# Self-attentions with product and V's bias on GpSimd, and cross attention 0 with context and mix in earlier slots

## The edit

In the self-attentions the product of the transposed result with the reciprocals moves from VectorE to GpSimd, VectorE's second transpose becomes a step of its own (`final`) two slots later, and there are two `joined` buffers. V's bias is no longer added to V but by GpSimd to the divided result (a0 and a1; a2 has none), from a copy of the bias laid out for it by four loads; V itself is copied by ScalarE. V's jobs move from slots (1,2), (1,3) to (0,2), (0,3), the output's from (0,3), (1,1) to (1,1), (1,2). In x0 `context` moves from slot 2 to slot 1, ahead of the queries, and `mix` from slot 3 to slot 2, behind the keys and behind the last transpose of its entry.

```diff
@@ -124,7 +124,7 @@
 
 ATTENTION_SEMS = """exp_ready exp_done max_ready max_done mask_done pv_ready pv_free ot_done rows_ready xnT_ready
 qk_ready hi_ready split_done v_ready v_done tm_ready tm_done max_in0 max_in1 fixed_in0 fixed_in1 wo_in stack_in0 stack_in1 x_in y_in0 y_in1
-ones_ready bias_loaded kept_out stats_ready rstd_ready apply_done bias_in add_done out_ready x_done dve_link pool_link""".split()
+ones_ready recip_ready joined_ready bias_loaded kept_out stats_ready rstd_ready apply_done bias_in add_done out_ready x_done dve_link pool_link""".split()
 
 CROSS_SEMS = """ctx_in0 ctx_in1 bias_in wo_in consts_ready ctxT_ready ctxT_done k_ready k_done v_ready v_done stats_ready
 rstd_ready xn_ready bias_done rows_ready rowsT_done q_ready q_done s_ready shift_done xexp_done rs_ready p_done pT_ready
@@ -307,7 +307,7 @@
                 wv = sb(st, tag + "wv", [P, DC, D])
                 wo = sb(st, tag + "wo", [P, 2, D])
                 qk_bias = sb(st, tag + "qk_bias", [P, 4])
-                v_bias = sb(st, tag + "v_bias", [P, D])
+                v_bias = sb(st, tag + "v_bias", [P, 4, HD])
                 o_bias = sb(st, tag + "o_bias", [P, D])
                 ln_s = sb(st, tag + "ln_s", [P, DC])
                 ln_b = sb(st, tag + "ln_b", [P, DC])
@@ -324,7 +324,7 @@
                 mx = [sb(st, f"{tag}mx{i}", [4 * QT, 2, P], F16) for i in range(2)]
                 turned = sb(st, tag + "turned", [P, 2, S])
                 recip = sb(st, tag + "recip", [P, 2, S // 32])
-                joined = sb(st, tag + "joined", [P, S])
+                joined = [sb(st, f"{tag}joined{i}", [P, S]) for i in range(2)]
                 OT = sb(st, tag + "OT", [P, 2, S])
                 kept = [sb(st, f"{tag}kept{i}", [P, QT, D]) for i in range(4)] if norm_twice else None
                 Y = [sb(st, f"{tag}Y{i}", [P, QT, D]) for i in range(2)] if add_experts else None
@@ -423,11 +423,11 @@
                     for b in range(B):
                         sides = {}
                         if b + 1 < B:
-                            sides[1, 2] = ("v", b + 1, 0)
-                            sides[1, 3] = ("v", b + 1, 1)
+                            sides[0, 2] = ("v", b + 1, 0)
+                            sides[0, 3] = ("v", b + 1, 1)
                         if b:
-                            sides[0, 3] = ("out", b - 1, 0)
-                            sides[1, 1] = ("out", b - 1, 1)
+                            sides[1, 1] = ("out", b - 1, 0)
+                            sides[1, 2] = ("out", b - 1, 1)
                         if b + 2 < B:
                             sides[2, 1] = ("rows", b + 2, 0)
                             sides[2, 2] = ("rows", b + 2, 1)
@@ -457,6 +457,8 @@
                                         side(6 + g % 2, "tm", b + 1, 0)
                                 if kt == 1 and late >= 0:
                                     step("norm", late // 16, late // 4 % 4)
+                                if kt == 3 and g in (0, 2) and (b or g):
+                                    step("final", b - (g == 0), int(g == 0))
                                 for unit_of in E[1:]:
                                     unit_of()
                                 if causal and not alibi:
@@ -474,6 +476,7 @@
                     pv(B - 1, 3, 2)
                     pv(B - 1, 3, 3)
                     step("norm", B - 1, 3)
+                    step("final", B - 1, 1)
                     side(6, "out", B - 1, 0)
                     side(7, "out", B - 1, 1)
 
@@ -496,7 +499,9 @@
                         n = load(sp, wqk[:], wqk_d.rearrange("(k p) n -> p k n", p=P))
                         if qk_bias_d is not None:
                             n += load(sp, qk_bias[:], qk_bias_d)
-                            n += load(sp, v_bias[:], broadcast_rows(v_bias_d, D))
+                            for j in range(4):
+                                n += load(sp, v_bias[32 * j:32 * j + 32, :, :],
+                                          v_bias_d.rearrange("(g j c) -> j g c", g=4, j=4)[j:j + 1].broadcast_to([32, 4, HD]))
                         if o_bias_d is not None:
                             n += load(sp, o_bias[:], broadcast_rows(o_bias_d, D))
                         if ln_scale_d is not None:
@@ -581,9 +586,7 @@
                             pool.wait_ge(A["pool_link"], at["link"])
 
                         if qk_bias_d is None:
-                            nc.gpsimd.memset(qk_bias[:], 0.0)
-                            last = nc.gpsimd.memset(v_bias[:], 0.0)
-                            link(last)
+                            link(nc.gpsimd.memset(qk_bias[:], 0.0))
                         pool.sem_inc(s["const_ready"], 1)
 
                         def source(b, which):
@@ -648,6 +651,27 @@
                                         in1=o_bias[:].rearrange("p (o d) -> p o d", o=1).broadcast_to([P, QT, D]),
                                         op=ALU.add))
                                     pool.sem_inc(A["bias_in"], 1)
+                            elif kind == "norm":
+
+                                b, g = arg
+                                tt, rr, to = turned[:, g % 2, :], recip[:, g % 2, :], joined[g // 2]
+                                blocks = tt.rearrange("p (n c) -> p n c", c=32)
+                                half = to[:].rearrange("p (n c) -> p n c", c=32)[:, :, HD * (g % 2):HD * (g % 2) + HD]
+                                if g % 2 == 0 and b:
+                                    pool.wait_ge(A["ot_done"], 2 * b + g // 2 - 1)
+                                pool.wait_ge(A["recip_ready"], n)
+                                last = nc.gpsimd.tensor_tensor(
+                                    out=half, in0=blocks[:, :, 0:HD],
+                                    in1=rr.rearrange("p (n o) -> p n o", o=1).broadcast_to([P, S // 32, HD]), op=ALU.mult)
+                                if v_bias_d is not None:
+                                    if n == 1:
+                                        pool.wait_ge(A["bias_loaded"], 1)
+                                    link(last)
+                                    last = nc.gpsimd.tensor_tensor(
+                                        out=half, in0=half,
+                                        in1=v_bias[:, g, :].rearrange("p (o c) -> p o c", o=1).broadcast_to([P, S // 32, HD]),
+                                        op=ALU.add)
+                                last.then_inc(A["joined_ready"], 1)
                             elif kind == "mask":
 
                                 b, g, kt = arg
@@ -806,6 +830,14 @@
                                 to = Pt[(b * 16 + g * 4 + kt + 1) % 3]
                                 nc.scalar.activation(to[:, hs[0]:hs[-1] + 1, 0:w], unit_view(bank, len(hs), w), ACT.Exp,
                                                      scale=1.0 / math.sqrt(HD)).then_inc(A["exp_done"], 1)
+                            elif kind == "v":
+                                b, i = arg
+                                if n == 1:
+                                    act.wait_ge(A["ones_ready"], 1)
+                                act.wait_ge(A["v_ready"], n)
+                                nc.scalar.activation(V[b % 2][:, 2 * i:2 * i + 2, :, 0:HD],
+                                                     ps[:, bank, :].rearrange("p (t h d) -> p t h d", t=2, h=H), ACT.Copy)\
+                                    .then_inc(A["v_done"], 1)
                             elif kind == "rows":
                                 b, c = arg
                                 if n == 1:
@@ -890,17 +922,16 @@
                                 b, g = arg
                                 pv, tt, rr = ps[:, 6 + g % 2, :], turned[:, g % 2, :], recip[:, g % 2, :]
                                 blocks = tt.rearrange("p (n c) -> p n c", c=32)
-                                whole = joined[:].rearrange("p (n c) -> p n c", c=32)
+                                if n > 2:
+                                    dve.wait_ge(A["joined_ready"], n - 2)
                                 dve.wait_ge(A["pv_ready"], n)
                                 nc.vector.transpose(tt, pv).then_inc(A["pv_free"], 1)
                                 dve.wait_ge(A["pv_free"], n)
-                                link(nc.vector.reciprocal(rr, blocks[:, :, HD]))
-                                last = nc.vector.tensor_tensor(
-                                    whole[:, :, HD * (g % 2):HD * (g % 2) + HD], blocks[:, :, 0:HD],
-                                    rr.rearrange("p (n o) -> p n o", o=1).broadcast_to([P, S // 32, HD]), ALU.mult)
-                                if g % 2:
-                                    link(last)
-                                    nc.vector.transpose(OT[:, g // 2, :], joined[:]).then_inc(A["ot_done"], 1)
+                                nc.vector.reciprocal(rr, blocks[:, :, HD]).then_inc(A["recip_ready"], 1)
```

(24 more changed lines are left out.)

## The computation

```python
# a0 (a1 has no mask, a2 has ALiBi and no biases), per batch entry
qkv = (x @ qkv_w + qkv_b).reshape(b, s, 3, h, hd)
att = jax.nn.softmax(jnp.where(causal_mask, -jnp.inf, q @ k.T) * scale)
out = jnp.einsum('bhqk,bkhd->bqhd', att, v) @ out_w + out_b
# x0
q = (Q @ Wq + bq).reshape(B, L, H, E)
k = (K @ Wk + bk).reshape(B, S, H, E)
v = (V @ Wv + bv).reshape(B, S, H, E)
out = jnp.einsum('bhls,bshd->blhd', softmax(scale * q @ k.T), v).reshape(B, L, H * E) @ We + be
# whole
x = x + a0(layernorm(x)); x = x + x0(layernorm(x), ctx); x = x + a1_and_ffn(layernorm(x))
x = x + a2(layernorm(x)); x = x + x1(layernorm(x), ctx, side); x = x + swiglu(layernorm(x))
```

## Baseline

| | |
|---|---|
| time, median of 3 | 3180.89 us (3178.75 to 3181.65) |
| profiled execution, its time / its span | 3179.72 us / 3178.1 us |
| TensorE busy (matmul) | 2802.9 us, 88% |
| VectorE busy | 1700.6 us, 54% |
| ScalarE busy | 1041.5 us, 33% |
| GpSimd busy | 522.5 us, 16% |
| mean granted TensorE clock | 0.95 of full |

### Profiler output for the unedited kernel

The page is one execution under the profiler, slowest core; times in us unless marked ns, Lnnn a source line. Parts: engine busy times, 40 slices in busy tenths (PEclk is TensorE's granted clock), DMA queues, the critical chain, the costliest instruction groups (busy, mean ns, idle before and its releaser), DMA issues. The chain is left out here.

```text
span 3178.1 us, 39705 instructions
## 1 busy us (share of the span) xinstructions
PE 2802.9 (88%) x15460; PEld 1673.1 (53%) x15460; DVE 1700.6 (54%) x2787; ACT 1041.5 (33%) x1360; POOL 522.5 (16%) x632
## 2 busy tenths in 40 slices
PE   7999997885899889699989996899998799996999
PEld 3445444552232223366678885455554677774555
DVE  5777775766888888333101111677776355542232
ACT  2434444541555555212122221344443122221110
POOL 2223224432221110002100001201000121110000
PEclk8999998996999999799999998899999799998999
DMA  6234222101111111210065554525241000000000
GB/s 98 35 49 53 30 27 68 45 1 45 49 45 35 34 40 36 100 43 32 21 199 186 180 178 119 70 34 68 35 54 47 12 3 1 2 0 30 20 13 20
DMA packets 152148, 171.16 MB, mean 54 GB/s; under 512 B 24876, under 2 KB 138668, under 8 KB 151980
## 3 DMA queue, kind: packets, MB, share of 16 engines
q1 hardware_dynamic: 147016, 154.54, 21.4%
q0 software_dynamic: 4992, 14.69, 1.6%
HBM read 88.69 MB, written 25.17 MB: 36 GB/s over the span
## 5 line engine op out<-in xcount | busy, mean ns | idle before, releaser
L888 DVE TENSOR_REDUCE a1Mx<-ps 128x2 f32<-128x1024 f32 x256 | 306.1, 1214 | 32.1 <-PE ps L722 28.9
L807 ACT ACTIVATE a1Pt<-ps 128x1024 f32<-128x1024 f32 x256 | 257.1, 1022 | 200.8 <-PE ps L700 200.3
L888 DVE TENSOR_REDUCE a2Mx<-ps 128x4 f32<-128x512 f32 (+2 forms) x192 | 196.7, 1040 | 53.2 <-PE ps L682 53.1
L888 DVE TENSOR_REDUCE a0Mx<-ps 128x4 f32<-128x512 f32 (+2 forms) x192 | 196.9, 1041 | 51.8 <-PE ps L682 50.6
L807 ACT ACTIVATE a0Pt<-ps 128x1024 f32<-128x1024 f32 (+1 forms) x192 | 164.1, 880 | 168.1 <-PE ps L705 166.5
L807 ACT ACTIVATE a2Pt<-ps 128x1024 f32<-128x1024 f32 (+1 forms) x192 | 164.1, 880 | 162.2 <-PE ps L682 162.2
L2109 PE MATMUL ps<-e_w,e_hT 128*128 128x256 f32 x768 | 172.2, 382 | 12.3 <-ACT e_hT L2136 12.3
L2136 ACT ACTIVATE e_hT<-ps,e_b 128x256 f32<-128x256 f32 x192 | 80.5, 470 | 300.9 <-PE ps L2100 300.9
L682 PE MATMUL ps<-mask_q,identb 128*128 128x128 bf16 (+2 forms) x704 | 175.8, 250 | 0.0
L2100 PE MATMUL ps<-e_xsT,e_w 128*128 128x256 f32 x768 | 171.4, 382 | 3.0 <-DMA e_w<-L_ffn_W 3.0
L2109 PEld LDWEIGHTS ps<-e_w,e_hT 128*128 128x128 f32 x768 | 144.0, 190 | 36.7 <-ACT e_hT L2136 18.1
(11 more groups left out here) (290 smaller groups left out, 5100.5 us busy)
## 6 DMA issues: line engine op xcount, KB each, us to landing
e_w<-L_ffn_W SPq DMA_DIRECT2D x48, 1024.0 KB, 7.6
a0Q<-a0parts SPq DMA_DIRECT2D x64, 128.0 KB, 4.1
a0K<-a0parts SPq DMA_DIRECT2D x64, 128.0 KB, 5.9
a1Q<-a1parts SPq DMA_DIRECT2D x128, 64.0 KB, 2.6
a1K<-a1parts SPq DMA_DIRECT2D x128, 64.0 KB, 2.6
a2Q<-a2parts SPq DMA_DIRECT2D x64, 128.0 KB, 4.0
a2K<-a2parts SPq DMA_DIRECT2D x64, 128.0 KB, 5.8
sorted_rows<-x0zeros SPq DMA_DIRECT2D x8, 768.0 KB, 3.9
```

The lines of the kernel that those rows point to most:

```text
L807: nc.scalar.activation(to[:, hs[0]:hs[-1] + 1, 0:w], unit_view(bank, len(hs), w), ACT.Exp, scale=1.0 / math.sqrt(HD)).then_inc(A["exp_done ...
L888: nc.vector.reduce_max(cols, unit_view(bank, len(hs), w), AX.X).then_inc(A["max_done"], 1)
```

## Measured

Faster: a run takes 0.94% less time than it did.

The changed kernel takes 3146.37 us (median of 5, 3145.19 to 3160.91) where the kernel before takes 3180.89 us (3178.75 to 3183.12) beside it: a ratio of 0.9906, 95% interval 0.9882 to 0.993. It is about 34 us faster. Two of the five runs took 3156.82 and 3160.91 us, the other three 3145 to 3146 us. The profiled execution has a span of 3143.5 us, against 3178.1 us.

What follows compares the result with a forecast made beforehand. TensorE bounds the kernel, busy nearly all the time, stopped by VectorE in self-attentions and ScalarE's copies in cross attention 0. 3180.9 - 15 - 15 + 3 - 3 = about 3151; it said 3153 us, range 3136 to 3172.

Steps and rivals of the forecast that it cites:

- 15 us of gain: Cross attention 0: waits of 20.8 and 6.4 us removed, some 12 us of new waits, net 15 us.
- I count a third of the 44.8 us: 15 us: Self-attentions: TensorE's waits for banks VectorE is still reducing total 44.8 us; a third, 15 us, counted as gain.
- the work taken off VectorE lay mostly where it had slack: Self-attentions: of about 83 us of product and V copies taken off VectorE, most fell where VectorE had slack.
- The delay of some 10 us that it feared for the exponentials: Self-attentions, in the slower case (about 3190 us, chance 0.06): GpSimd's product and V's copies delay work about 10 us in all.
- the context copied a slot earlier removes the 20.8 us, the mix moved off the values the 6.4 us: Cross attention 0: both moves end the waits for ScalarE's copies, 20.8 us at the keys, 6.4 us at the values.
- only just transposed: Cross attention 0: keys wait 20.8 us for ScalarE's copy of the turned context, which has only just been transposed.
- the new waits: Cross attention 0: queries wait for a copy of about 1 us, seven times; mix closely follows the last transpose; some 12 us.
- Small terms: Self-attentions: GpSimd's detour at the stages' ends costs 3 us; the starts give about 3 us back.
- The detour over GpSimd at the stages' ends: Self-attentions, each stage's end: the detour is bare there, about +1 us each, 3 us.
- The starts: Self-attentions, stage starts: about 3 us back, as V no longer queues behind VectorE's norms.
- an estimated 500 ns each: Self-attentions: GpSimd takes 256 columns in an estimated 0.5 us by size, twice with a bias.

## Review

### Why the prediction was right in its time and wrong in its steps

The forecast was 3153 us, 3136 to 3172; 3146.37 us came. That it lay so near is luck, the sum of two errors: the self-attentions gained 41 to 46 us where 15 us were forecast, and cross attention 0 lost about 10 us where 15 us of gain were forecast.

**Main cause of the measured outcome.** In the self-attentions the product of the next entry's rows with V's weights was moved into slots (0,2) and (0,3), of an entry's 16 slots the third and fourth. Before, slot (0,2) had no such job, and right behind it, at the first scores for the maxima of slot (0,3), TensorE waited while VectorE worked off a cluster of transposes, product and statistics. With this one job (the first half of V) moved and nothing else in the kernel, the time was 3147.37 us, 33.8 us less than before, practically that of the whole change. The trace of before shows in the first self-attention (a0) a wait of 1.62 us there in five entries, and behind three of them the granted clock at 0.50 of full instead of 1.00; with the job moved these entries have no wait there, the clock stays at 1.00, and an entry takes 52.3 us instead of 54.9 to 56.8 us. Over five entries of a0 TensorE's idle time fell by 6.7 us (19.9 to 13.2 us), and the same 1802 matmuls were busy for 8.8 us less (257.8 to 249.0 us), as the granted clock rose from 0.97 to 1.00: more than half of this gain is the clock. In layer 1's self-attention (a2) the wait was 1.06 us, the clock had stayed at 1.00, and an entry takes 53.92 us instead of 55.15 us.

**The step that failed for the self-attentions: "I count a third of the 44.8 us: 15 us", all of it put down to work taken off VectorE.** The 44.8 us are TensorE's waits for VectorE's maxima in the kernel before. The prediction named the moved slots nowhere as a source. With only the slots of V's and the output's jobs moved the kernel took 3150.18 us, with the whole change of the self-attentions but the slots 3159.32 us (22 us less than before), with both 3142.02 us, cross attention 0 being as before in all three. And the waits were taken at their face value, where behind them the lower clock made matmuls of 0.85 us take 1.23 us and those of 1.94 us take 2.71 or 3.73 us. That cost is in no row of waits; it is in the busy time of TensorE, which fell from 428.2 us in a0 to 414.8 us with the changed self-attentions (part of it at the stage's start, where the clock was also low for less long). That the work taken off VectorE lay mostly where it had slack was right: with the product back on VectorE, some 50 us of its time, the kernel took 3144.84 us, 3 us more, which is within the noise. The delay of some 10 us that it feared for the exponentials did not come from V's copies: TensorE's waits for them in the second self-attention (a1) grew from 14.1 to 17.3 us, and to 16.9 us with the one job moved and V still copied by VectorE.

**The step that failed for cross attention 0: "the context copied a slot earlier removes the 20.8 us, the mix moved off the values the 6.4 us".** The 20.8 us were the keys' wait for ScalarE's copy of the turned context, the 6.4 us the values' wait for its copy of the mix (the weights times V). The prediction also took the context as only just transposed; in the kernel before it was transposed by 590.8 us, but ScalarE took it up at 593.25 us, behind an exponential that had waited for VectorE. The first wait did go, and the new waits came as forecast (5.9 us at the queries and 4.4 us at the mix, some 12 us said). But the wait at the values grew from 6.4 to 20.9 us, so that these waits are 31.2 us in all for 27.2 us before. ScalarE's copy of the mix stands behind its normalisation, which waits 4.1 us before the change and 4.3 us after it for the statistics from GpSimd; from the queries' first matmul to the values' it is 16.3 us before (584.4 to 600.7 us) and 16.4 us after (571.9 to 588.3 us). What TensorE no longer waits at the keys it waits at the values. Around that unchanged stretch an entry became longer, 30.5 us for 27.3 us: from the second slot's scores to the queries 4.0 us for 2.6 us, since the context is turned there and a copy is waited for, and from the values to those scores 10.2 us for 8.5 us, since the clock fell to 0.50 behind the wait of 4.2 us, in each of five entries. Here are TensorE's timelines, before and then after:

```profile
573.37 1.13 PE L1148 MATMUL ps<-x0wv,x0ctxT 128*128 128x256 f32 x4 [1.28 <-ACT x0OT L1259]
...
574.34 1.88 PE L1174 MATMUL ps<-x0Kd,x0qT 128*128 128x512 f32 x4
```

```profile
588.26 1.60 PE L1169 MATMUL ps<-x0wv,x0ctxT 128*128 128x256 f32 x4 [4.18 <-ACT x0OT L1280]
589.66 2.71 PE L1195 MATMUL ps<-x0Kd,x0qT 128*128 128x512 f32 x3
```

With the context's move alone the stage of cross attention 0 took 248.6 us, with both moves 248.4 us, with neither 236.8 to 240.3 us in six kernels: it is the context's move that costs. The mix's move alone was not tried.

**Small terms.** They held. The detour over GpSimd at the stages' ends made the output's wait there 1.2, 1.1 and 0.3 us longer, 2.6 us for 3 forecast. The starts, where TensorE's transposes wait for VectorE, lost 2.6 us of 81.5 us, for 3 forecast. GpSimd's product took 619 to 636 ns and the bias 728 ns, for an estimated 500 ns each; this cost little: TensorE's wait for GpSimd's mask of the weights in a0 rose from 0.4 to 4.0 us.

### What to carry to other kernels

Where TensorE waits for a cluster on another engine, look first for a piece of TensorE's own work, from elsewhere in the order, that can stand in the gap: one line did here what a new division of work between three engines had been built for. Before a wait is counted as a gain, ask whether the work behind it hangs on a chain of other engines that runs past it; if so, the wait only moves. Here 20.8 us at the keys went, 14.5 us more came at the values and 10.3 us at two new places, and an entry took 30.5 us for 27.3 us. Count a wait together with what the next matmuls take after it, from rows at both levels of the clock.

### What the runs showed of the hardware

The clock's part was larger than expected: over five entries of a0, 17.1 us at 0.50 and 8.8 us of TensorE's busy time. But the length of a wait does not tell here whether the clock falls. In a0 of the kernel before, five waits of 1.62 us between busy stretches were followed three times by 0.50 and twice by 1.00. In cross attention 0 of the same kernel the waits of 2.84 us and 1.28 us in one entry left the clock at 1.00; in the kernel with only the self-attentions changed, in which that stage has the same order of jobs, the clock fell to 0.50 at six waits of 2.85 us. The waits of 4.18 us and 4.60 us came with 0.50 in every entry. What decides at the shorter ones stays open.

In the self-attentions of the kernel before, VectorE's product of 128x256, all in SBUF, took 0.43 us, but 1.82 us where it met GpSimd's addition of 128x1024. In the kernel with the first half of V alone moved it began at 232.79 us and ended at 234.61 us, and the addition had run from 231.99 to 234.34 us:

```profile
231.99 2.35 POOL L646 TENSOR_TENSOR X<-X,a0o_bias 128x1024 f32<-128x1024 f32 x1
...
232.79 1.82 DVE L898 TENSOR_TENSOR a0joined<-a0turned,a0recip 128x256 f32<-128x256 f32 x1
```

In the kernel before a product took 1.82 us five times in a0, each time with the product's end 0.28 us behind the addition's. In a1 it meets only shorter work of GpSimd and takes 0.60 us six times. This is why the same product had a mean of 659 ns in a0 and 457 ns in a1. The Trainium skill, page "SBUF — State Buffer", section "Who interferes with whom", calls the port pair that VectorE and GpSimd share an exclusive lock; this trace agrees, with an end 0.27 us behind GpSimd's in the lines above.
